# Output sums of a mixture-of-experts layer: accumulators in SBUF replaced by adding transfers into DRAM

### What is the reference?

```python
h = hidden_states                                    # x, 64 x 64 x 256 float32
g = jnp.einsum('bsd,edf->ebsf', h, Wg)               # 8 experts, D = 256, F = 1024
u = jnp.einsum('bsd,edf->ebsf', h, Wu)
expert_outs = jnp.einsum('ebsf,efd->ebsd', silu(g) * u, Wd)
expert_output = jnp.einsum('be,ebsd->bsd', gating_probs, expert_outs)
shared = jnp.einsum('bsf,fd->bsd', silu(h @ Sg) * (h @ Su), Sd)
return x + (1.0 - sg) * expert_output + sg * shared
```

### What does the change do?

The scaled tiles are no longer added in SBUF. SyncE's queue copies x into the output in units 8 to 11 (eight DRAM to DRAM transfers), and after each group GpSimd's queue adds `work[:, t]` to the output by a transfer with `accum_op`. The accumulators are neither stored nor loaded, but for the last pair, whose sums are loaded once, 16 units before the end; the last group is added to them in SBUF as before (the lines that only declare or rename semaphores are left out below). `work` has its own half for each tile in all groups. Apart from that, the x operands of group 0 are stored by SyncE's queue and not by ScalarE's; in units 1 to 6 ScalarE copies `p7_sb` ahead of `hi_sums`; and `hi_tokens` stands ahead of the second Silu of a unit, no longer behind it.

```diff
         w_scratch = nc.dram_tensor("w_scratch", [2 * NF, P, 2, NOPER * P], F32, kind="Internal").ap()
         ds_scratch = nc.dram_tensor("ds_scratch", [P, 2, 4 * P], F32, kind="Internal").ap()
         x_copy = nc.dram_tensor("x_copy", [NP - 2, 2, P, K, TB], F32, kind="Internal").ap()
-        acc_scratch = nc.dram_tensor("acc_scratch", [NP, P, 2 * K * TB], F32, kind="Internal").ap()
         raw_landed = [sem(f"raw_landed{i}") for i in range(2)]
...
             raw_loads.setdefault(n, []).append(k)
-        def closing_steps(g):
-            return {2: ("scale", 0), 3: ("add", 0), 4: ("scale", 1), 5: ("add", 1)} if g == NG - 1 else \
-                   {4: ("scale", 0), 5: ("add", 0), 6: ("scale", 1), 7: ("add", 1)}
+        def scaling_unit(g, t):
+            return 1 if g <= COPIED else (2, 4)[t] if g == NG - 1 else (4, 6)[t]
         COPIED = NP - 1
...
                     sp.dma_start(stage[:, k % 2, 4 * P:], w_dram[e, s]).then_inc(raw_landed[k % 2], 16)
             def load_tokens(g, t):
-                sp.dma_start(out_acc[:, g % 2, t], x_dram[2 * g + t]).then_inc(acc_landed[g % 2], 16)
+                sp.dma_start(out_acc[:, g % 2, t], x_dram[2 * g + t]).then_inc(xt_landed[g % 2], 16)
             def load_whole(g):
...
                 sp.wait_ge(x_stored[g % 2], 32)
                 sp.dma_start(xop[:, g % 2].rearrange("p o h n -> p (o h n)").bitcast(F32), x_scratch[g % NP]).then_inc(x_landed[g % 2], 16)
-            def store_acc(g):
-                sp.wait_ge(acc_done[0], g + 1)
-                sp.wait_ge(acc_done[1], g + 1)
-                sp.dma_start(acc_scratch[g % NP], out_acc[:, g % 2].rearrange("p t k n -> p (t k n)")).then_inc(acc_stored[g % 2], 16)
-            def store_out(g):
-                for t in range(2):
-                    sp.wait_ge(acc_done[t], g + 1)
-                    sp.dma_start(out_dram[2 * (g % NP) + t], out_acc[:, g % 2, t]).then_inc(stored, 16)
-            def load_acc(g):
-                sp.wait_ge(acc_stored[g % 2], 16 * ((g - 2) // 2 + 1))
-                if g < NP:
-                    load_tokens(g, 0)
-                    load_tokens(g, 1)
-                else:
-                    sp.dma_start(out_acc[:, g % 2].rearrange("p t k n -> p (t k n)"),
-                                 acc_scratch[g % NP]).then_inc(acc_landed[g % 2], 32)
+            def store_x_first():
+                sp.wait_ge(xlo_done, NX)
+                sp.dma_start(x_scratch[0], xop[:, 0].rearrange("p o h n -> p (o h n)").bitcast(F32)).then_inc(x_stored[0], 16)
             load_raw(0)
...
                 if n + 3 < NF:
                     load_raw(n + 3)
+                if n == 1:
+                    store_x_first()
                 if n == 2:
                     for j in range(2 * (NP - 2)):
                         sp.dma_start(x_copy[j // 2, j % 2], x_dram[j + 4]).then_inc(tokens_copied, 16)
+                if NF <= n < NF + NP:
+                    for t in range(2):
+                        sp.dma_start(out_dram[2 * (n - NF) + t], x_dram[2 * (n - NF) + t]).then_inc(out_begun, 16)
                 for k in raw_loads.get(n, ()):
...
                 if f == 1 and NP <= g + 1 < NG:
                     load_x(g + 1)
-                if f == 3 and 1 <= g <= COPIED:
-                    store_acc(g - 1)
-                if f == 4 and 2 <= g + 1 < COPIED + 2:
-                    load_acc(g + 1)
-                if f == 0 and COPIED + 2 <= g < NG:
-                    if g - 2 < NG - NP:
-                        store_acc(g - 2)
-                    else:
-                        store_out(g - 2)
-                if f == 2 and COPIED + 2 <= g < NG:
-                    if g - 2 < NG - NP:
-                        load_acc(g)
-                    else:
-                        sp.wait_ge(stored, 32 * (g - 2 - (NG - NP) + 1))
-                        sp.dma_start(out_acc[:, g % 2].rearrange("p t k n -> p (t k n)"),
-                                     acc_scratch[g % NP]).then_inc(acc_landed[g % 2], 32)
-                if f == 6 and g == NG - 1:
-                    store_out(g - 1)
-            sp.wait_ge(acc_done[0], NG)
+                if n == NU - 2 * NF:
+                    for t in range(2):
+                        sp.wait_ge(added[t], 16 * (NG - NP))
+                        sp.dma_start(out_acc[:, (NG - 1) % 2, t], out_dram[2 * NP - 2 + t]).then_inc(last_landed, 16)
+            sp.wait_ge(last_first, 1)
             sp.dma_start(out_dram[2 * NP - 2], out_acc[:, (NG - 1) % 2, 0]).then_inc(stored, 16)
             for d in range(K):
                 sp.wait_ge(last_acc, d + 1)
                 sp.dma_start(out_dram[2 * NP - 1][:, d], out_acc[:, (NG - 1) % 2, 1, d]).then_inc(stored, 16)
-            sp.wait_ge(stored, 16 * (2 * NP - 1 + K))
+            for t in range(2):
+                sp.wait_ge(added[t], 16 * (NG - 1))
+            sp.wait_ge(stored, 16 * (1 + K))
         @block.gpsimd
         def _(pool):
+            def add_out(t, c):
+                if c < NP:
+                    pool.wait_ge(out_begun, 16 * NT)
+                else:
+                    pool.wait_ge(added[t], 16 * (c - NP + 1))
+                pool.wait_ge(sum_scaled[t], c + 1)
+                pool.dma_start(out_dram[2 * (c % NP) + t], work[:, t], accum_op=ALU.add).then_inc(added[t], 16)
             for n in range(NF, NU):
+                g, f = divmod(n - 5, NF)
+                for t in range(2):
+                    if n >= NF + 5 and g > 0 and f == scaling_unit(g, t):
+                        add_out(t, g - 1)
                 e, s = n // NF // NP, n % NF
...
                 pool.dma_start(gu_w[:, n % 4].bitcast(F32),
                                w_scratch[e % 2 * NF + s, :, :, :NGU * P]).then_inc(gu_landed[n % 4], 16)
+            add_out(1, NG - 2)
         @block.tensor
...
                     pe.wait_ge(closed[t], g - COPIED)
                 elif g > 0:
-                    pe.wait_ge(scaled_done[t], g)
+                    pe.wait_ge(sum_scaled[t], g)
             def down_wait(t, m):
...
             def copy_sums(t, c):
                 act.wait_ge(d_done[t], plain((c + 1) * NF))
-                act.wait_ge(acc_done[t], c)
+                act.wait_ge(added[t], 16 * c)
                 nc.scalar.copy(work[:, t].rearrange("p k n -> p (k n)"),
...
                     if n == 0:
                         hi_token(0, B22)
+                    act.wait_ge(p_done[7], n + 1)
+                    nc.scalar.copy(p7_sb[:], gu_ps[:, BV, :]).then_inc(p7_copied, 1)
                     if 0 < n < NF - 1:
                         hi_sums(n + 1)
-                    act.wait_ge(p_done[7], n + 1)
-                    nc.scalar.copy(p7_sb[:], gu_ps[:, BV, :]).then_inc(p7_copied, 1)
                     if n == 0:
...
                         nc.scalar.copy(C22, total[:]).then_inc(total_copied, 1)
                         round_h(1, m)
+                    if g + 1 < NP:
+                        hi_tokens(g + 1, f)
                     act.wait_ge(p_done[3], n + 1)
                     h_free(1, n)
                     nc.scalar.activation(h2[:, n % 2], gu_ps[:, BY, :], ACT.Silu).then_inc(s2_done, 1)
-                    if g + 1 < NP:
-                        hi_tokens(g + 1, f)
-                    if g < NP and f == 2:
+                    if 0 < g < NP and f == 2:
                         store_x(g)
...
                 dve.wait_ge(closed[t], c - COPIED + 1)
                 nc.vector.tensor_tensor(a, a, x, ALU.mult).then_inc(sum_scaled[t], 1)
-            def accumulate_sums(t, c):
-                dve.wait_ge(sum_scaled[t], c - COPIED + 1)
-                dve.wait_ge(acc_landed[c % 2], 32 * (c // 2 + 1))
-                acc = out_acc[:, c % 2, t].rearrange("p k n -> p (k n)")
-                nc.vector.tensor_tensor(acc, acc, work[:, t].rearrange("p k n -> p (k n)"),
-                                        ALU.add).then_inc(acc_done[t], 1)
             def coef_of(g, t):
...
                 c = coef_of(g, t)
                 c = bass.AP(c.tensor, c.offset, [c.ap[0], [0, K], c.ap[1], [0, SEQ]])
-                if t == 1 or g > 0:
-                    dve.wait_ge(acc_done[1 - t], g + t)
-                nc.vector.tensor_tensor(work[:, 0].rearrange("p k (b n) -> p k b n", b=BPB),
+                if g > 0:
+                    dve.wait_ge(added[t], 16 * g)
+                nc.vector.tensor_tensor(work[:, t].rearrange("p k (b n) -> p k b n", b=BPB),
                                         down_ps[:, t].rearrange("p k (b n) -> p k b n", b=BPB), c,
-                                        ALU.mult).then_inc(scaled_done[t], 1)
-            def accumulate(t, m):
-                g = m // NF
-                dve.wait_ge(scaled_done[t], g + 1)
-                dve.wait_ge(acc_landed[g % 2], 32 * (g // 2 + 1))
-                acc = out_acc[:, g % 2, t].rearrange("p k n -> p (k n)")
-                nc.vector.tensor_tensor(acc, acc, work[:, 0].rearrange("p k n -> p (k n)"),
```

(34 more changed lines are left out.)

### What does the profiler show before the change?

How to read it: one execution, slowest core, us unless ns; L and a number is a source line. 1 busy time by engine, 2 the same in 40 slices (tenths; PEclk the granted TensorE clock), 3 DMA queues, 4 the chain that set the end, 5 groups by cost and what they waited for, 6 DMA issues and landing times.

```text
span 2171.4 us, 29961 instructions
## 1 busy us (share of the span) xinstructions
PE 2153.2 (99%) x9435; PEld 1774.4 (82%) x9435; DVE 1668.5 (77%) x2739; ACT 1356.1 (62%) x2464; POOL 202.6 (9%) x284
## 2 busy tenths in 40 slices
PE   8999899999999999999999999999999999999999
PEld 6888788888888888888888888888888888888887
DVE  7877578877787778877778777777778778876667
ACT  6566456666666656666666666666666666665554
POOL 0100001010010001010010010010010010010010
PEclk9999999999999999999999999999999999999999
DMA  7788857788678967797788867886789768886542
GB/s 279 279 301 315 348 218 287 300 331 304 251 288 293 330 222 279 294 340 266 267 308 323 325 241 271 295 324 228 275 309 344 275 253 321 307 319 236 227 164 90
DMA packets 111884, 609.37 MB, mean 281 GB/s; under 512 B 11568, under 2 KB 27952, under 8 KB 98864
## 3 DMA queue, kind: packets, MB, share of 16 engines
q1 hardware_dynamic: 70688, 335.34, 39.8%
q0 software_dynamic: 40320, 256.92, 33.6%
q10 hardware_dynamic: 720, 15.20, 1.8%
HBM read 467.96 MB, written 141.56 MB: 281 GB/s over the span
## 4 chain that ended last, share of the span: by engine, by line
PE 95%; DMA 2%; DVE 1%; ACT 1%; issue 0%; SPq 0%; DVEq 0%; ACTq 0%
PE gu_ps L473 20%; PE gu_ps L475 20%; PE gu_ps L474 20%; PE down_ps L484 9%; PE down_ps L485 9%; PE down_ps L486 9%; PE down_ps L532 2%; PE down_ps L533 2%; PE down_ps L534 2%; DMA acc_scratch<-out_acc 1%; DMA stage<-w 1%; SPq L405 0%; ACT xop L649 0%; DMA w_scratch<-split 0%; ACT h L801 0%
## 5 line engine op out<-in xcount | busy, mean ns | idle before, releaser
L473 PE MATMUL gu_ps<-xop,gu_w 128*128 128x512 f32 x2016 | 787.7, 391 | 12.4 <-ACT gu_ps L744 6.9
L475 PE MATMUL gu_ps<-xop,gu_w 128*128 128x512 f32 x2016 | 785.8, 390 | 0.0
L474 PE MATMUL gu_ps<-xop,gu_w 128*128 128x512 f32 x2016 | 785.3, 390 | 0.0
L971 DVE TENSOR_TENSOR u<-p_sb,gu_ps 128x512 f32<-128x512 f32 x288 | 197.8, 687 | 393.2 <-PE gu_ps L475 391.6
L473 PEld LDWEIGHTS gu_ps<-xop,gu_w 128*128 128x128 f32 x2016 | 379.1, 188 | 98.6 <-ACT gu_ps L744 10.1
L985 DVE TENSOR_TENSOR h<-u,h 128x512 f32<-128x512 f32 x576 | 396.0, 690 | 82.2 <-ACT h L801 70.8
L475 PEld LDWEIGHTS gu_ps<-xop,gu_w 128*128 128x128 f32 x2016 | 379.0, 188 | 79.3
L474 PEld LDWEIGHTS gu_ps<-xop,gu_w 128*128 128x128 f32 x2016 | 379.2, 188 | 78.1
L801 ACT ACTIVATE h<-gu_ps 128x512 f32<-128x512 f32 x288 | 172.1, 598 | 402.2 <-PE gu_ps L475 402.2
L464 POOL DMA_DIRECT2D gu_w<-w_scratch x280 | 202.4, 723 | 1929.5 <-PE gu_ps L475 1709.7
L810 DVE TENSOR_TENSOR hop<-h,hop 128x512 fp32r<-128x512 f32 x545 | 373.8, 686 | 0.7 <-ACT hop L665 0.7
(11 more groups left out here) (63 smaller groups left out, 1598.2 us busy)
## 6 DMA issues: line engine op xcount, KB each, us to landing
gu_w<-w_scratch POOLq DMA_DIRECT2D x280, 896.0 KB, 6.4
xop<-x_scratch SPq DMA_DIRECT2D x32, 3584.0 KB, 17.9
w_scratch<-split SPq DMA_DIRECT2D x128, 576.0 KB, 4.4
acc_scratch<-out_acc SPq DMA_DIRECT2D x32, 1024.0 KB, 6.3
out_acc<-acc_scratch SPq DMA_DIRECT2D x32, 1024.0 KB
stage<-w SPq DMA_DIRECT2D x72, 384.0 KB, 3.8
dn_w<-w_scratch SPq DMA_DIRECT2D x64, 256.0 KB, 7.7
x_scratch<-xop ACTq DMA_DIRECT2D x4, 3584.0 KB, 15.2
```

What stands on the lines that cost most here:

```text
L473: nc.tensor.matmul(out, gu_w[:, s, 0, c], xop[:, x, b, 0], start=first, stop=False, skip_group_check=True)
L474: nc.tensor.matmul(out, gu_w[:, s, 1, c], xop[:, x, b, 0], start=False, stop=False, skip_group_check=True)
L475: return nc.tensor.matmul(out, gu_w[:, s, 0, c], xop[:, x, b, 1], start=False, stop=True, skip_group_check=True)
L971: nc.vector.tensor_tensor(u2[:], p7_sb[:], gu_ps[:, BY, :], ALU.add).then_inc(u2_done, 1)
```

### How long did it take before?

| what | value |
|---|---|
| median of 3 runs | 2171.66 us (2169.94 to 2172.65) |
| profiled execution: its own time | 2173.2 us |
| its span | 2171.4 us |
| PE busy | 2153.2 us (99%), 9435 matmuls |
| DVE busy | 1668.5 us (77%) |
| ACT busy | 1356.1 us (62%) |
| DMA moved | 609.37 MB, mean 281 GB/s |
| SyncE's queue (q1), GpSimd's queue (q0) | 39.8% and 33.6% of 16 engines |

### Did it help?

The edit saved 0.50% of the run time.

The changed kernel takes 2160.47 us (median of 6 runs, 2159.80 to 2163.33) against 2171.80 us before; the ratio is 0.9950, 95% interval [0.9937, 0.9963], that is 11.3 us less. The profiled execution of the changed kernel took 2163.33 us, the slowest of its six (the other five took 2159.80 to 2160.98 us), and its span is 2161.5 us. What its trace shows of stalls is thus likely more than the median run had.

A forecast was written before the change was run, and what follows sets the result against it. The prediction took TensorE to bound the kernel nearly everywhere, with gains only before 300 us. It summed 2171.7 - 6 - 3 + 1 = 2163.7 us and predicted 2164 us, 2157 to 2174 us in 8 of 10 cases.

The forecast's parts named there:

- TensorE bounds the kernel, and additions and accumulator traffic after the first four groups are worth nothing.: After the first four groups: removing 64 VectorE additions and most of 64 MB accumulator traffic, off the path, gains about nothing.
- 6 us of a loss of 10 us between 180 and 300 us come back: Between 180 and 300 us: 45 missing matmuls are 10 us; taking accumulator transfers off SyncE's queue regains 6 us.
- TensorE waits 6.9 us for ScalarE's copy: At the L744 copy: seven waits, 2.9 us within the stall; moving token roundings into ScalarE's idle time gains another 3 us.
- 1 us against it for the copies of x and the additions: Eight DRAM copies around 60 to 85 us and adding transfers ahead of gu_w loads cost 1 us.
- The way to the other side: Additions of 15 us or more delay gu_w loads; 70 at 0.3 us stall: about 2185 us; slower by over 0.2%: 0.14.

### Why was the prediction right in its sum, and not in its terms?

The main cause of the gain of 11.3 us is not the adding transfer but the three changes of order that came with it: with them alone the kernel before took 2162.5 us (8.0 us less by its ratio), with the adding transfers alone 2168.6 us (2.6 us less). The prediction had it the other way round, 5 us for the transfers (6 less 1) and 3 us for the orders, and that the sum came near is luck.

- *TensorE bounds the kernel, and additions and accumulator traffic after the first four groups are worth nothing.* Right. Between 300 and 2120 us TensorE issued 8024 matmuls before and 8023 after, though VectorE was busy for 71 us less.
- *6 us of a loss of 10 us between 180 and 300 us come back, since the accumulator store held SyncE's queue for 22.7 us.* Mis-sized: the whole part with the adding transfers measured 2.6 us (0.7 to 4.6), and the changed kernel's trace shows 13 matmuls more in this stretch, 3 us, of which the orders may have a share (with the orders alone, and the accumulator store as slow as ever, there were 10 more between 210 and 300 us). The prediction read only the last of two stalls in a row and gave it the loss of both; each cost about 21 matmuls, 5 us. The first (2.9 us idle, at 239 us) is there without any accumulator store too (3.4 us idle with the adding transfers alone). A 3584 KB load of x, issued 3 us ahead of a split store in the same queue, and a 3584 KB store of x on ScalarE's queue keep that split store from landing for 25.5 us before and 27.4 us after, and ScalarE, and through it TensorE, wait for it. In the changed kernel's trace this one stall has 4.4 us of idle time, with the lower clock behind it. Shown: with that x store 37 us later the split store landed in 17.3 us, no idle time was left, and the kernel took 2156.9 us. The expected gain thus stayed behind another crowd of transfers in the same place. Open: how much the accumulator store itself cost. With only the token roundings moved it still took 22.5 us, and the stall behind it was gone all the same.
- *TensorE waits 6.9 us for ScalarE's copy, 2.9 us of it in the stall and the rest, 4 us, at the token roundings; moving them gives 3 us.* The cause and the size are right: alone they saved 2.8 us (0.9 to 4.8). The working is not: 5.6 of the 6.9 us lie in the two stalls (2.9 and 2.7 us), and the five waits at the roundings have 1.3 us of idle time. They cost more than they show, 15 matmuls or 3.4 us, and the two errors met.
- *1 us against it for the copies of x and the additions.* Not seen: between 60 and 210 us the changed kernel has no idle time and 663 matmuls, as many as with the orders alone; with the transfers alone it has 650 against 649 before. No wait of TensorE for `gu_w` behind an addition appeared.
- *The missing terms.* The gap of 2.8 us at 50 us, with the clock of 0.68 from 55 to 60 us behind it, was not looked at, and the earlier store of group 0's x operands was named nowhere in the sum. It saved 3.3 us alone (1.5 to 5.2). The orders in all gave 5 us more than forecast and the transfers 2.4 us less, and so the sum came out near: 8 us were forecast and 11.3 us measured.
- *The way to the other side*, an adding transfer of 15 us or more, did not come: the median was 5.8 us. The slowest took 27.0 us, and TensorE did not wait for it.

The copy of `p7_sb` ahead of `hi_sums` was not run alone. The three orders together saved 8.0 us, the other two singly 3.3 and 2.8 us; the rest of 2 us is within the intervals. The traces hint at about 1.4 us for it: up to 60 us the kernel with all three orders issued 227 matmuls, with the x store alone moved 221 (and moving the roundings alone gave none there: 204, as before).

### What carries over to other kernels?

Count the matmuls in equal windows before and after: with equal counts in the steady stretch, the whole gain is in the start-up, and each small reordering in the diff has to be priced there beside the change that gives it its name. When a large transfer is taken off a stall, look for the next transfers that are in flight at that time; here moving one store of 3584 KB that nobody needed soon gave 3.6 us, no less than the 2.6 us (0.7 to 4.6) of the whole change to adding transfers. Moving such a transfer pays only if it doesn't land beside the next large one: the x load of 3584 KB, issued 15 us later, met the x store, and the kernel took 2163.9 us. Compare the profiled execution's time with the median before pricing a stall by its trace: here the changed kernel's profile, of its slowest run, showed a stall worth 7 us, and its removal gave 3.6 us by medians.

### What did the runs show of the hardware?

The adding transfers move fewer bytes and use more of the DMA engines. In all, 579 MB against 609 MB were moved, but the three data queues' shares add up to 78.3% (43.9 + 33.1 + 1.3) against 75.2% (39.8 + 33.6 + 1.8). If the `gu_w` loads kept their 33.6%, the 36.7 MB of additions took 10.3% of the engines, 0.28% per MB against 0.13% per MB for `gu_w`: by this estimate about twice the engine time of a plain byte. SyncE's queue kept its share per MB (0.119% before, 0.122% after), which speaks for the assumption; no run isolates it. The Trainium skill, DMA: Bandwidth & Descriptors, "Anatomy of one DMA — SWDGE (gpsimd) path", gives 2.0 us plus the bytes at 436 GB/s for one transfer of GpSimd's queue; an estimate by that page is 3.2 us for 512 KB, against 5.8 us measured with the addition in it and with other transfers under way.

A small store can wait long behind a large load in the same queue, and longer yet if another queue is busy: the split store of 576 KB that takes 4.4 us as a rule in the kernel before took 17.3 us behind the x load and 27.4 us when the x store ran too. With the x load issued 15 us later, a split store just ahead of it and 3 us behind the x store took 17.4 us, so being ahead in its own queue did not save it. The Trainium skill, DMA: Bandwidth & Descriptors, "Queues, rings and completion order", has each queue as one ring on every engine, taken in ring order, and an engine as going round among the rings that have work; the numbers agree with that.
